# Adding the identity to W1's diagonal tiles by accumulating DMAs instead of on VectorE

### What is the reference?

```python
# x: (8, 512, 2048), one sequence for each core
x = x + einsum('bsi,boi->bso', x, weight[itok_B_3_7])        # first stage, W0 = the chosen weight
base = einsum('bti,oi->bto', x, W) + b                       # second stage, W1 = W
low  = einsum('btr,bro->bto', einsum('bti,bir->btr', x, lora_As[itok_B_0_23]), lora_Bs[itok_B_0_23])
x = x + base + low * 2
```

### Which lines change?

The identity is no longer added by VectorE. GpSimd, after its gathers of W0, waits for each W1 chunk that holds diagonal tiles and issues one DMA for each such tile, which reads the identity from HBM and accumulates it into the slot; VectorE waits for these DMAs ahead of the chunk's sums. A chunk has none, one or two such tiles: in block 0 the chunks 0 to 3, in block 1 the chunks 4 to 7. Two other edits come with it. x chunks 2 to 4 wait for pieces of W0, and later ones for the chunk just before instead of the one before that; two of the 22 warm-up matmuls go, and three are added that wait for the first weights. The last tile of c is added as a whole and stored in two row halves, from SyncE and ScalarE, instead of two column halves.

```diff
-    WARM = 22
+    WARM = 20
+    FILL = 3
...
-        return sum(len(eye_places(i)) for i in range(n + 1))
+        return sum(len(eye_places(i)) for i in range(n % RAW1, n + 1, RAW1))
...
             for i, (first, last) in enumerate(x_chunks):
-                if i > 1:
-                    sp.wait_ge(x_loaded[i - 2], 16)
+                if 1 < i < 5:
+
+                    sp.wait_ge(w0_first[i], 16)
+                elif i >= 5:
+                    sp.wait_ge(x_loaded[i - 1], 16)
...
-                if c_done(BLOCKS - 1, quarter, tt) < len(adds):
-                    sp.wait_ge(c_added, c_done(BLOCKS - 1, quarter, tt))
-                    sp.dma_start(c_rows(BLOCKS - 1, quarter, tt), c[:, quarter, tt]).then_inc(y_stored, 16)
-                    continue
-                for half in range(2):
-                    cols = slice(half * OW // 2, (half + 1) * OW // 2)
-                    sp.wait_ge(last_half_added, half + 1)
-                    sp.dma_start(c_rows(BLOCKS - 1, quarter, tt)[:, cols], c[:, quarter, tt, cols]
-                                 ).then_inc(y_stored, 16)
+
+                lines = slice(0, P if (quarter, tt) != stored_quarters(BLOCKS - 1)[-1] else P // 2)
+                sp.wait_ge(c_added, c_done(BLOCKS - 1, quarter, tt))
+                sp.dma_start(c_rows(BLOCKS - 1, quarter, tt)[lines], c[lines, quarter, tt]).then_inc(y_stored, 16)
...
+            def add_eye(n):
+
+                if eye_places(n):
+                    pool.wait_ge(w1_loaded[n % RAW1], (n // RAW1 + 1) * 16)
+                for place, col in eye_places(n):
+                    pool.dma_start(w1_raw[n % RAW1][:, place, col:col + P], eye[:, 0:P], accum_op=ALU.add
+                                   ).then_inc(eye_added[n % RAW1], 16)
...
+            for n in range(len(chunks)):
+                add_eye(n)
...
+            quarter, tt = stored_quarters(BLOCKS - 1)[-1]
+            lines = slice(P // 2, P)
+            act.wait_ge(c_added, c_done(BLOCKS - 1, quarter, tt))
+            act.dma_start(c_rows(BLOCKS - 1, quarter, tt)[lines], c[lines, quarter, tt]).then_inc(y_stored, 16)
...
                 if eye_places(n):
-                    dve.wait_ge(eye_loaded, 16)
-                for place, col in eye_places(n):
-                    cols = raw[:, place, col:col + P]
-                    dve.tensor_tensor(cols, cols, eye_sb[:, 0:P], ALU.add).then_inc(eye_added, 1)
-                if eye_places(n):
-                    dve.wait_ge(eye_added, eyes_until(n))
+                    dve.wait_ge(eye_added[n % RAW1], eyes_until(n) * 16)
...
-                    if a < len(adds) - 1:
-                        dve.tensor_tensor(c[:, quarter, tt], bank[:], before, ALU.add).then_inc(c_added, 1)
-                        continue
-                    for half in range(2):
-                        cols = slice(half * OW // 2, (half + 1) * OW // 2)
-                        dve.tensor_tensor(c[:, quarter, tt, cols], bank[:, cols], before[:, cols], ALU.add
-                                          ).then_inc(last_half_added, 1)
+                    dve.tensor_tensor(c[:, quarter, tt], bank[:], before, ALU.add).then_inc(c_added, 1)
...
-            for i in range(WARM):
+            for i in range(WARM + FILL):
+                if i == WARM:
+
+                    pe.wait_ge(w0_first[0], 16)
                 mm = pe.matmul(warm[:], x_part(1, KT - 2)[:, 0:P], x_part(1, KT - 1), start=(i == 0),
-                               stop=(i == WARM - 1))
+                               stop=(i == WARM + FILL - 1))
```

More of the change, by code:

```diff
@@ L295, in build @@
         w1_sum = sem("w1_sum")
-        eye_added = sem("eye_added")
+        eye_added = [sem(f"eye_added{i}") for i in range(RAW1)]
         s2_done = sem("s2_done")
@@ L303, in build @@
         c_stored = [sem(f"c_stored{quarter}") for quarter in range(4)]
-        last_half_added = sem("last_half_added")
         y_stored = sem("y_stored")
```

### What does the profiler show before the change?

One profiled execution on the slowest core, in us unless ns is written; L12 is line 12 of the kernel. 1 busy time (PEld: TensorE's weight loads), 2 busy tenths in 40 slices (PEclk: granted clock), 3 DMA queues, 4 the chain that ended last, 5 costly groups with the idle time before them and its releaser, 6 DMA issues.

```text
span 353.0 us, 3983 instructions; the slowest of 8 cores (350.6 to 353.0 us)
## 1 busy us (share of the span) xinstructions
PE 345.0 (98%) x1510; PEld 284.2 (81%) x1510; DVE 229.6 (65%) x350; ACT 126.9 (36%) x175; POOL 38.3 (11%) x39
## 2 busy tenths in 40 slices
PE   7899999999999999999999999999999999999995
PEld 5688888888888888888888888888888887888884
DVE  2462342262357777541489999996589989997482
ACT  2342333152143343421252354454432334455410
POOL 3234141221211222111000000000000000000000
PEclk9999999999999999999999999999999999999999
DMA  5999433223231413312462885635453699831034
GB/s 135 286 308 248 179 121 119 80 100 119 63 115 63 119 59 121 118 60 82 128 178 91 173 213 165 165 114 150 114 159 89 134 223 269 241 124 54 2 121 119
DMA packets 14195, 48.71 MB, mean 138 GB/s; under 512 B 1728, under 2 KB 2112, under 8 KB 14048
## 3 DMA queue, kind: packets, MB, share of 16 engines
q1 hardware_dynamic: 9360, 30.50, 32.8%
q0 software_dynamic: 4816, 17.96, 16.1%
HBM read 44.26 MB, written 4.19 MB: 137 GB/s over the span
## 4 chain that ended last, share of the span: by engine, by line
PE 87%; DMA 5%; DVE 5%; issue 1%; POOL 1%; ACT 0%; DVEq 0%
PE bank L701 48%; PE bank L787 12%; PE bank L788 12%; PE bank L789 12%; DMA w_raw<-w1T 3%; PE bank L714 2%; DMA w_start<-w0T,index 2%; DVE c L602 2%; DVE w_lo L585 1%; PE bank L723 1%; DMA rows_sb<-rows 1%; POOL w_start L403 1%; DVE w_raw L567 1%; DVE s L579 1%; DVE w_raw L568 0%
## 5 line engine op out<-in xcount | busy, mean ns | idle before, releaser
L701 PE MATMUL bank<-x_hi,w_hi 128*128 128x512 f32 x256 | 98.8, 390 | 1.2 <-DVE w_lo L519 1.1
L701 PE MATMUL bank<-x_lo,w_hi 128*128 128x512 f32 x256 | 98.6, 389 | 0.0
L701 PE MATMUL bank<-x_hi,w_lo 128*128 128x512 f32 x256 | 98.6, 389 | 0.0
L787 PE MATMUL bank<-w_hi,x_hi 128*128 128x512 f32 x224 | 87.3, 390 | 0.7 <-DVE w_lo L585 0.7
L789 PE MATMUL bank<-w_lo,x_hi 128*128 128x512 f32 x224 | 87.2, 389 | 0.0
L788 PE MATMUL bank<-w_hi,x_lo 128*128 128x512 f32 x224 | 87.1, 389 | 0.0
L465 ACT ACTIVATE w_hi<-w_raw 128x512 fp32r<-128x512 f32 x96 | 57.0, 626 | 83.0 <-DVE w_raw L568 36.3
L519 DVE TENSOR_TENSOR w_lo<-w_raw,w_hi 128x1024 fp32r<-128x1024 f32 x28 | 34.2, 1223 | 62.3 <-ACT w_hi L440 62.3
L585 DVE TENSOR_TENSOR w_lo<-w_raw,w_hi 128x512 fp32r<-128x512 f32 x96 | 62.5, 686 | 15.1 <-ACT w_hi L465 14.9
L440 ACT ACTIVATE w_hi<-w_raw 128x1024 fp32r<-128x1024 f32 x28 | 29.6, 1059 | 81.8 <-PE bank L701 67.0
L701 PEld LDWEIGHTS bank<-x_hi,w_hi 128*128 128x128 f32 x256 | 48.0, 188 | 11.7 <-issue 2.0
(11 more groups left out here) (47 smaller groups left out, 175.8 us busy)
## 6 DMA issues: line engine op xcount, KB each, us to landing
w_raw<-w1T SPq DMA_DIRECT2D x16, 768.0 KB, 5.7
w_raw<-w1T SPq DMA_DIRECT2D x16, 512.0 KB, 5.0
y<-c SPq DMA_DIRECT2D x15, 256.0 KB, 6.2
x_raw<-xT SPq DMA_DIRECT2D x5, 512.0 KB, 6.3
x_raw<-xT SPq DMA_DIRECT2D x4, 256.0 KB, 5.0
bias<-bias SPq DMA_DIRECT2D x4, 256.0 KB, 9.0
x_last<-xT SPq DMA_DIRECT2D x1, 512.0 KB, 7.0
w_raw<-w0T,index POOLq DMA_INDIRECT x28, 4.7
```

Of the source, the lines that this page charges most:

```text
L701: mm = pe.matmul(bank[:], w0_split[g % SLOTS0][w_part][:, place], x_part(x_low, k), start=(k == 0 and not w_part and not x_low), stop=(k = ...
L787: pe.matmul(bank[:], x_hi, w_hi[:], start=new, stop=False, skip_group_check=goes_on)
```

### How fast was the old version?

| | |
|---|---|
| median of 3 runs | 356.15 us (356.02 to 356.39) |
| the profiled execution | 354.83 us, span 353.0 us on the slowest core (cores 350.6 to 353.0) |
| busy share of the span | PE 98%, VectorE 65%, ScalarE 36%, GpSimd 11% |
| granted TensorE clock, by core | 0.998 to 1.0 |
| loads of W1 chunks, us from issue to landing | 5.7 (768 KB) and 5.0 (512 KB), medians of 16 each |

### Faster or slower?

The edit cost 3.8% of the run time.

The changed kernel took 370.11 us (median of 4 runs) against 356.08 us before: a ratio of 1.0382, with a 95% interval of 1.0349 to 1.0416. By the medians that is 14.0 us slower, and 13.6 us by the ratio, where 2.9 us slower was forecast.

The account below looks back on a forecast made before the run. TensorE, busy 98% of the span, was taken as the bound: 356.15 - 1.1 (start gap) + 4.3 (chunk 6's later sums) = 359.3 us, shaded to 359.0 us, range 355.2 to 361.5 us.

Parts of the forecast that it names:

- freeing VectorE gains nothing: Whole kernel: TensorE is busy 98% of the span, so work that VectorE loses is worth nothing by itself.
- chunk 6 of block 1: Second gap, at W1 chunk 6: transfers take 4.2 to 4.8 us, sums start 4.3 us later, nearly all reaching the end.
- should hide their transfers: Other chunks with an identity tile: their slots come free earlier, so their transfers should hide; no cost was added.
- 1.1 us gained at the start: Near the start: piece 1 of W0 lands more than a microsecond earlier, and TensorE's 1.1 us gap goes.
- the old gap: TensorE's 1.1 us wait for VectorE near the start, before the change; forecast to go.

Follow-up runs that it names:

- plain writes: The whole change, but GpSimd's transfers write the identity over the diagonal tiles instead of accumulating into them: 366.19 us against 355.25 us, ratio 1.0301.

### Why was the prediction right in direction and wrong in size?

**The main cause.** W1 arrives in chunks; VectorE forms sums of a chunk and then splits the operands from which TensorE works. Each addition of the identity became a transfer of 64 KB that starts only when the chunk has landed, and it stands in VectorE's program order between that landing and the splits that TensorE needs next. It took 2.4 to 8.0 us from issue to landing (median 3.5 us) for a step that took VectorE 0.28 us. VectorE waited 19.0 us for it at six places; TensorE's waits in the second stage rose from 0.7 to 9.9 us, and the lower granted clock cost about 3.3 us more, by an estimate from its mean of 0.991 over the span. Of the 14.6 us by which the span grew, TensorE's added waits are 5.5 us in block 1, 3.7 us in block 0 and 0.2 us at the start, the clock 3.3 us, longer warm-up matmuls 0.7 us; some 1.1 us stay unassigned. With the identity back on VectorE and all the rest of the change kept, the kernel took 356.04 us (ratio 0.9996); with an instruction on GpSimd in place of the transfer, 356.41 us (ratio 1.0007). So the transfer is the cause, and not the second engine.

**Right: that freeing VectorE gains nothing.** The prediction held that TensorE bounds the kernel, and that only its waits matter. VectorE did 4.6 us less and the kernel was no faster for it in any run.

**Right in mechanism, mis-sized: chunk 6 of block 1.** The prediction took two issues and the smallest landing in the trace, 2.29 us, for this chunk's identity, and came to sums 4.3 us later. Sums began 8.9 us after the chunk's landing (293.91 to 302.77 us) where they had begun 0.5 us after it, so 8.4 us later; the landing on the chain took 7.94 us. The load itself took 7.11 us in place of 9.57 us, which gave part of it back: TensorE's stalls in this phase, behind chunks 5 and 6, rose from 0.7 to 6.2 us. In that stretch the transfer engines were 98% busy (285 to 300 us), with loads, bias and stores, and they had been as full before the change (1.02 by the same view), when this chunk's load took 9.57 us against a median of 5.7 us. With accumulating transfers for the chunks of block 1's first phase alone, the landing took 10.51 us and TensorE stalled for 6.05 us. A smallest landing was used for a place where the transfer engines were full. With block 0's stores left out, the landing took 4.74 us, the two stalls 1.7 us and the kernel 363.91 us. The Trainium skill, in "DMA: Bandwidth & Descriptors", section "Anatomy of one DMA — SWDGE (gpsimd) path", fits a transfer from GpSimd as 2.0 us plus its bytes over 436 GB/s, an estimate of 2.15 us for 64 KB; the trace's minimum of 2.4 us is near it and its median and maximum are far above. The same page of the Trainium skill says in the section "Issuing engines are not separate DMA queues" that transfers from all issuing engines share the same 16 DMA engines and interleave; the effect of the stores on GpSimd's transfers agrees (7.94 us with them, 4.74 us without).

**Wrong: that other chunks "should hide their transfers".** The prediction gave the other chunks with identity tiles no cost, because their slots come free earlier; it did not add load and transfer up against the time until the chunk's sums. Three further places failed that sum:

- chunk 1 of block 0, at the end of the first stage: VectorE stood 3.56 us and fell behind, and TensorE lost 0.8 and 0.5 us near 200 us;
- the second phase's first chunk in block 0: loaded at 212.81 us, landed 8.05 us later, its sum begun at 226.09 us; VectorE waited 4.55 us and TensorE 2.39 us;
- chunk 5 of block 1: VectorE waited 3.88 us and TensorE 2.7 us.

With the transfers for block 1's first phase only, the kernel took 364.95 us; the 5 us from there to 370.11 us are, by medians, mostly block 0's, a rough split, as that run's stalls in this phase were 7.4 us and the changed kernel's 6.2 us.

**Missing: the clock.** The prediction priced a stall at its own length. After the stalls of 2.39 and 3.52 us TensorE soon ran at half its rate, one matmul in 0.43 us instead of 0.23 us (1.2 in place of 2.4 GHz), and the granted clock was 0.66 and 0.65 over about 5 us around their ends. By this a stall cost up to 1.7 us beyond itself (an estimate: 0.34 x 5.0 us).

**Wrong: 1.1 us gained at the start.** The prediction had the second piece of W0 land over a microsecond earlier once x chunks wait for weights. It did land earlier, at 11.70 us instead of 13.29 us, and the old gap went. But the third x chunk now left only at 11.71 us and landed at 18.76 us, and ScalarE splits it ahead of the next piece of W0. TensorE stood for 1.3 us one piece later, at 20.4 us. On this core the gap had moved. With the edits of start and tail alone it was gone on six of the eight cores, but 1.9 and 2.1 us long on the other two, one of them the slowest; the kernel took 356.04 us (ratio 0.9996, 0.9953 to 1.0040). No gain shows, though the interval alone would not exclude one of 1.1 us.

### What carries over to other kernels?

Before a short step on an engine is moved into a transfer, add the load, the issue and a landing as long as this stretch's own transfers take, and hold the sum against the time until the result is needed, for every place; here 0.28 us became 2.4 to 8.0 us, in line with all later work. If an engine must be relieved, an instruction on an idle engine can do it at a length that hides: here GpSimd's additions left the time unchanged (ratio 1.0007). Where TensorE stalls, look at the granted clock behind the stall and count what it shows.

### What did the runs show that was not expected?

- Accumulating makes the issue on GpSimd longer, 0.86 instead of 0.53 us at the median, and not the landing: 3.5 us accumulating and 3.6 us plain, at the median of 20. About 3 us of the 14.0 us go with accumulating. One place where the two traces differ is the first chunk of block 0's second phase: behind it TensorE stood for 0.4 to 2.7 us on five of the eight cores with accumulating, and on none with plain writes.
- The clock did not fall after every stall: matmuls stayed at 0.23 us after the stall of 2.71 us that ended at 297.42 us, and slowed to 0.43 us after one of 2.39 us. With the identity back on VectorE they slowed so after a stall of 1.92 us at the start (granted clock 0.66 from 22 to 27 us on the slowest core). The length of a stall alone did not decide it.
- GpSimd's own addition of a 128 x 128 tile took between 0.45 and 3.98 us (median 0.87 us) where VectorE took 0.28 us, and still no wait of TensorE came of it in the second stage.
